# Attention rows reach the transpose through SBUF instead of DRAM, with three staging places for weights

### Which function is being tuned?

```python
h = _layernorm(x) * (1 + ca) + sa
q, k, v = (h @ W.T for W in (Wq, Wk, Wv))       # 8 heads of 128
...
logits = tanh((q.k + rel_shift(q.rel_k)) / 50) * 50
attn = softmax(logits, axis=-1)
out = einsum('bhnck,bnkhd->bnchd', attn, v_ctx)
out = out.reshape(B, nb * CHUNK, H * D)[:, :S]
x = x + ga * (out @ Wpost.T)
h = _layernorm(x) * (1 + cb) + sb
x = x + gb * (sigmoid(xr @ W_r.T) * (relu(xk @ W_k.T) ** 2 @ W_v.T))   # xr, xk: mixes of h and the row before
```

### What does the change do?

The DRAM tensor `a2d` goes. A group's rows are moved by one to three DMAs from `ao` into row-major token-tile buffers `avr`, two of them, which lie in the fourth staging buffer `st[3]`; the transposing DMA reads these. Tiles from number 56 on rotate through three staging places, and each is loaded when the tile three before it has been used.

```diff
+def av_pieces(gn):
+    b, gi, g0, nq = GRP[gn]
+    out, at, row = [], BLK[b][0] + g0, 0
+    while row < nq:
+        n = min(nq - row, 128 - at % 128)
+        out.append((row, n, at // 128, at % 128))
+        at, row = at + n, row + n
+    return out
+
+AO_DONE = [16 * sum(len(av_pieces(i)) for i in range(gn % 2, gn + 1, 2)) for gn in range(20)]
...
-    a2d = nc.dram_tensor("a2d", [T, HID], BF16, kind="Internal").ap()
...
+    avr = [st[3][:, 512 * i:512 * i + 512].bitcast(BF16) for i in range(2)]
...
     def slot_of(n):
-        return n % 8 if n < EARLY else (n - EARLY) % 4
+        return n % 8 if n < EARLY else (n - EARLY) % 3
...
     def before_in_slot(n):
-        return n - 8 if n < EARLY else (EARLY - 8 + n - EARLY if n < EARLY + 4 else n - 4)
+        return n - 8 if n < EARLY + 3 else n - 3
...
             if gn >= 2:
-                v.wait_ge(s_ao[gn % 2], 16 * (gn // 2))
+                v.wait_ge(s_ao[gn % 2], AO_DONE[gn - 2])
...
-        def store_av(gn):
-            b, gi, g0, nq = GRP[gn]
+        def move_av(gn):
             q.wait_ge(d_nrm, gn + 1)
-            q.dma_start(out=a2d[BLK[b][0] + g0:BLK[b][0] + g0 + nq, :], in_=ao[gn % 2][0:nq, :]).then_inc(s_ao[gn % 2], 16)
-
-        def load_av(tl):
+            if gn == 0:
+                q.wait_ge(d_mod, USE[("ga", 3)])
+            for row, n, tl, first in av_pieces(gn):
+                if tl >= 2 and first == 0:
+                    q.wait_ge(s_av[(tl - 2) % 3], 16 * ((tl - 2) // 3 + 1))
+                q.dma_start(out=avr[tl % 2][first:first + n, :], in_=ao[gn % 2][row:row + n, :]).then_inc(s_ao[gn % 2], 16)
+
+        def transpose_av(tl):
             gn, r = last_of(tl), ROWS[tl]
-            q.wait_ge(s_ao[gn % 2], 16 * (gn // 2 + 1))
+            q.wait_ge(s_ao[gn % 2], AO_DONE[gn])
             if gn:
-                q.wait_ge(s_ao[(gn - 1) % 2], 16 * ((gn - 1) // 2 + 1))
+                q.wait_ge(s_ao[(gn - 1) % 2], AO_DONE[gn - 1])
             if tl >= 3:
                 q.wait_ge(p_po, 2 * tl - 4)
             q.dma_start_transpose(out=avt[tl % 3][:].rearrange("p (h w) -> p h w", h=H)[:, :, 0:r],
-                                  in_=a2d[128 * tl:128 * tl + r, :]).then_inc(s_av[tl % 3], 16)
+                                  in_=avr[tl % 2][0:r, 0:1024]).then_inc(s_av[tl % 3], 16)
...
-        for n in range(56, 60):
+        for n in range(56, 59):
             stage(n)
...
-                stage(POS[(name, ct)] + 4)
+                stage(POS[(name, ct)] + 3)
...
-                store_av(gn)
+                move_av(gn)
...
-                        load_av(tl)
+                        transpose_av(tl)
```

More of the change, by code:

```diff
@@ L169, in build_program @@
     s_sh = [sem(f"shx_full{i}") for i in range(2)]
-    s_ao = [sem(f"ao_stored{i}") for i in range(2)]
+    s_ao = [sem(f"ao_moved{i}") for i in range(2)]
     s_av = [sem(f"avt_full{i}") for i in range(3)]
@@ L199, in slot_of @@
     def slot_of(n):
-        return n % 8 if n < EARLY else (n - EARLY) % 4
+        return n % 8 if n < EARLY else (n - EARLY) % 3
     def fill_of(n):
-        return n // 8 + 1 if n < EARLY else EARLY // 8 + (n - EARLY) // 4 + 1
+        return n // 8 + 1 if n < EARLY else EARLY // 8 + (n - EARLY) // 3 + 1
     def before_in_slot(n):
-        return n - 8 if n < EARLY else (EARLY - 8 + n - EARLY if n < EARLY + 4 else n - 4)
+        return n - 8 if n < EARLY + 3 else n - 3
     def xbuf(n):
```

### What did one profiled run look like?

The page is one execution under the profiler, slowest core; times in us unless marked ns, Lnnn a source line. Parts: engine busy times, 40 slices in busy tenths (PEclk is TensorE's granted clock), DMA queues, the critical chain, the costliest instruction groups (busy, mean ns, idle before and its releaser), DMA issues.

```text
span 628.6 us, 9883 instructions; the slowest of 8 cores (618.5 to 628.6 us)
## 1 busy us (share of the span) xinstructions
PE 503.6 (80%) x3006; PEld 277.2 (44%) x3032; DVE 397.7 (63%) x654; ACT 275.3 (44%) x534; POOL 66.1 (11%) x88
## 2 busy tenths in 40 slices
PE   0256668878766978978869989879797999999997
PEld 0112334544443645635536556445343454545452
DVE  0874510159954677557977767967369797877253
ACT  2043777334335755333325665334313636363521
POOL 2200100201140021001210311000010101010000
PEclk9999988779888979998999999989988999999999
DMA  6789974797376679758776467864853544302021
GB/s 212 232 249 331 345 249 141 243 283 271 121 173 228 210 195 319 261 169 291 212 227 235 110 174 235 279 234 126 184 155 138 151 138 115 138 20 102 0 102 39
DMA packets 64403, 119.98 MB, mean 191 GB/s; under 512 B 35936, under 2 KB 36384, under 8 KB 64352
## 3 DMA queue, kind: packets, MB, share of 16 engines
q1 hardware_dynamic: 62304, 114.14, 57.5%
q0 software_dynamic: 2048, 5.21, 3.3%
HBM read 89.62 MB, written 22.04 MB: 178 GB/s over the span
## 4 chain that ended last, share of the span: by engine, by line
PE 42%; DMA 23%; DVE 16%; issue 9%; ACT 5%; SPq 4%; DVEq 1%; POOL 0%; ACTq 0%; POOLq 0%
DMA a2d<-ao 7%; PE PD L422 7%; PE PAV L422 6%; PE PD L324 5%; DMA x2d<-xc 4%; PE PSC L422 4%; PE PD L413 4%; PE PD L402 3%; PE PD L334 3%; PE PAV L413 3%; ACT h L895 2%; DMA wt<-wq 2%; DVE shh L576 2%; PE PSC L413 2%; DVE wt L644 2%
## 5 line engine op out<-in xcount | busy, mean ns | idle before, releaser
L324 PE MATMUL PD<-h,wt 128*128 128x420 bf16 (+2 forms) x520 | 105.9, 360 | 8.1 <-DVE k L652 5.2
L324 PEld LDWEIGHTS PD<-h,wt 128*128 128x128 bf16 x520 | 52.0, 103 | 52.6 <-issue 18.7
L334 PE MATMUL PD<-wt,h 128*120 128x512 bf16 (+1 forms) x320 | 73.9, 386 | 0.0
L402 PE MATMUL PD<-wt,av 128*128 128x512 bf16 (+1 forms) x249 | 61.5, 394 | 13.1 <-DMA av<-a2d 11.1
L1047 POOL TENSOR_TENSOR mv<-mv,c_nh 128x1 f32<-128x1 f32 (+1 forms) x34 | 32.2, 948 | 353.9 <-DVE mv L553 342.6
L906 ACT CAST vt<-PD 120x512 bf16<-120x512 f32 (+1 forms) x40 | 23.5, 591 | 78.9 <-PE PD L334 66.5
L334 PEld LDWEIGHTS PD<-wt,h 128*120 128x120 bf16 (+1 forms) x320 | 41.5, 133 | 25.8 <-issue 1.8
L576 DVE COPY shh<-shx 112x960 bf16<-112x960 bf16 x20 | 45.1, 2253 | 7.5 <-DMA shx<-mir 5.4
L895 ACT ACTIVATE h<-PAV,col_sa,col_ca 128x128 bf16<-128x128 bf16 (+7 forms) x128 | 43.0, 455 | 11.5 <-PE PAV L299 11.3
L402 PEld LDWEIGHTS PD<-wt,av 128*128 128x128 bf16 (+1 forms) x264 | 25.6, 101 | 42.1 <-issue 17.9
L652 DVE TENSOR_SCALAR k<-PD 128x420 bf16<-128x420 f32 (+1 forms) x36 | 21.3, 600 | 32.5 <-PE PD L324 19.6
(11 more groups left out here) (148 smaller groups left out, 877.4 us busy)
## 6 DMA issues: line engine op xcount, KB each, us to landing
st<-wcol SPq DMA_DIRECT2D x24, 512.0 KB, 8.9
xc<-x_in SPq DMA_DIRECT2D x17, 512.0 KB, 4.7
x2d<-xc SPq DMA_DIRECT2D x16, 512.0 KB, 6.0
out<-st SPq DMA_DIRECT2D x16, 512.0 KB, 2.6
xt<-x_in SPq DMA_DIRECT2D x15, 512.0 KB, 10.6
st<-wk SPq DMA_DIRECT2D x12, 512.0 KB, 7.2
st<-wv SPq DMA_DIRECT2D x12, 512.0 KB, 5.5
st<-wmod SPq DMA_DIRECT2D x12, 512.0 KB, 5.9
```

Source lines behind the costliest of these rows:

```text
L324: m = t.matmul(out=ps[:, 0:n], lhsT=w[:, 1024 * ct + 128 * ot:1024 * ct + 128 * ot + 128], rhs=hb[b % 3][:, CW * ct + lo:CW * ct + lo + n] ...
L334: mm = t.matmul(out=ps[0:m, 0:512], lhsT=hb[b % 3][:, CW * ct + g0:CW * ct + g0 + m], rhs=wt[2][:, 1024 * ct + 512 * hf:1024 * ct + 512 * ...
L402: m = t.matmul(out=ps[0:r, 0:512], lhsT=avt[tl % 3][:, 128 * h:128 * h + r], rhs=wt[3][:, 1024 * h + 512 * hf:1024 * h + 512 * hf + 512], ...
```

### How fast was the old version?

| | before |
|---|---|
| median of 3 runs | 634.5 us |
| profiled execution, span of the slowest core | 628.6 us (cores 618.5 to 628.6) |
| TensorE busy, matmuls | 503.6 us (80%) |
| VectorE busy | 397.7 us (63%) |
| ScalarE busy | 275.3 us (44%) |
| share of the chain that ended last: TensorE, DMA, VectorE | 42%, 23%, 16% |
| of it, attention rows to DRAM (a2d<-ao) | 7% |
| issue to landing, median: sb and cb tiles, wpost tiles, gb and ga tiles | 8.9, 5.3, 5.9 us |
| transpose from DRAM (av<-a2d), from SBUF (q<-xn) | 3.3, 2.7 us |
| moved by DMA | 119.98 MB, mean 191 GB/s |

### What was expected?

Over the attention schedule the prediction took TensorE, in order with VectorE, and SyncE, which issues nearly every transfer in order and stands at each wait, as the bound: 634.5 - 4 + 7 = 637.5 us, range 630 to 645.

### Faster or slower?

Slower: a run takes 1.5% more time than it did.

The kernel after takes 643.4 us (median of 4 runs, 639.03 to 646.22) against 635.4 us for the kernel before beside it: a ratio of 1.0147, 95% interval 1.0094 to 1.0199. It is slower. The ratio, which is not the quotient of these two medians, makes it some 9 us (the medians are 8.0 us apart), where the prediction said 3.

The account below looks back on a forecast made before the run.

Parts of the forecast that it names:

- the shorter lead would outweigh what the new way saves: Over the attention schedule: some 7 us added by the lost staging place against some 4 us saved; slower given 0.52.
- the terms of the sum, 4 us off and 7 us on: Some 4 us less from moving attention rows inside SBUF, some 7 us more from loading weight tiles with three places.
- a run with one tile per slot (wpost, sb, gb) would lose a slot or so: In three stretches using a tile every slot, VectorE waits 2 to 3 us more each, some 7 us in all.
- the lead of 6.6 us: Time from a tile's issue to its use at one tile per slot, down from 8.8 us; landings take 5.3 to 8.9.
- runs with one tile in two slots keep 13 us of lead and lose nothing: Where the schedule uses a tile every second slot, three places still leave 13 us of lead, so no loss.
- The wait of 6.4 us: VectorE's wait in the kernel before, with four places, taken as being for sb tiles.
- the way through SBUF would save 4 us: Attention rows moved inside SBUF, not through DRAM: about half of 20 groups lie on the chain, some 4 us less.
- its doubts: Most of SyncE's wait for attention rows is queueing, which the new move inherits; move and transpose still land in series.
- its 0.5 us for a move: Estimated saving on each move of attention rows when it goes inside SBUF and not to DRAM: 0.5 us.
- its 0.6 us for a transpose: Estimated saving on each transpose when it reads SBUF: 3.3 us from DRAM, 2.7 us from SBUF for the later ones.
- one more issue in a group that crosses a tile border: On SyncE, each group whose rows cross a token-tile boundary pays one extra issue of 0.35 us.
- The strongest way to the other side: SBUF landings 2 us shorter, SyncE regains 40 us, lost place never felt: about 628 us; faster given 0.29.

### Why was the prediction right about slower and short on the size?

The kernel with three staging places and the rows moved inside SBUF took 643.4 us, 1.5% more than before, and the main cause of these 9 us is the lost staging place: each weight or modulation tile (wpost, wr, cb, sb, gb, by the matrix that it is a part of) is issued when the third tile before it has been used, not the fourth, and comes late; VectorE waits for it, TensorE waits for VectorE, and its granted clock falls. With three places alone, and the attention rows still going through DRAM, the kernel took 644.6 us, 2.0% more than before (interval 1.6 to 2.5%); with four places and the rows moved inside SBUF it took 634.8 us, 0.4% more (0.05 to 0.7%).

**That the shorter lead would outweigh what the new way saves: right.** The kernel is slower, as said with a chance of 0.52, and VectorE's mean wait for sb, cb and gb tiles rose from 4.2 to 15.9 us. But 643.4 us stands near the upper end of the range (630 to 645), and the terms of the sum, 4 us off and 7 us on, don't lead to it: the new way cost 2 us with four places where it was to save 4, and the lost place taken alone cost 12 to 13 us (644.6 against 633.0 us, 2.0%). That the time fell inside the range is in part the width of the range.

**That a run with one tile per slot (wpost, sb, gb) would lose a slot or so, 2 to 3 us, three times: mis-sized.** In the profiled executions the gb tiles alone cost 7.0 us, sb 1.9 us and wpost no more than 1. Two things were left out of the sum. The first is the queue: the lead of 6.6 us was set against the landing of the load alone, though the issue of that load stands in SyncE's queue behind a wait for another landing. A tile's way is the two in series: at the gb tiles the place was free at about 318 us, but SyncE stood 5.0 us for the moves, which had landed by 323.35, issued the transpose and then the tile at 324.7, and VectorE had it at 329.8, some 12 us after the place was free, where the lead is 6.6. With the transpose of one token tile put behind the gb loads, nothing else changed, the time from attention group 9 to group 11 (of 20), where the gb tiles are used, fell from 48.1 to 43.2 us (41.1 before the change). With another transpose and four loads of residual rows, each of which waits for a landing, put behind the loads too, and still three places, the whole kernel took 638.0 us in the place of 643.4; that edit also took 2 MB of transfers out from between the tiles, so the share of the waits alone stays open. The second is TensorE's clock: its gap at the gb tiles grew from 2.9 to 7.7 us, and in the 8 us behind the gap the granted clock was 0.64, so that eight matmuls of 512 columns took 3.62 us and not 1.89. That is 1.7 us on this group and, as an estimate from (1 - 0.64) x 8 us, some 3 us in all. The other cores have it too: over 310 to 350 us the granted clock is 0.86 or 0.87 on all eight, where it was 0.94 to 1.00. The Trainium skill ("TensorE: Matmul & The Clock Gate", Part 1) says that an idle array is clocked at half rate and returns to full rate after a busy stretch; the trace agrees, with 426 ns for a 512-column matmul right after the gap and 216 ns eight us later.

**That runs with one tile in two slots keep 13 us of lead and lose nothing: wrong.** Over the cb tiles 3.7 us were lost, and VectorE's mean wait for them rose from 0.4 to 6.7 us. A lead of 13 us was counted, but the first cb tiles aren't one in two slots: the schedule uses wr tiles in every second slot from 18 to 32 and cb tiles in every second one from 29 to 43, so slots 28 to 33 use a tile each, and the cb tiles of slots 31 and 33 are issued three slots ahead, 6.6 us. The wait of 6.4 us that the prediction read as one for sb tiles was in fact in part for cb tiles (2.4 us of it, three waits), so this stretch was short already. On top of that SyncE stands there in waits of up to 9.4 us for stored x2 rows to land and up to 7.7 us for the moves, and the loads leave between them. With some of those waits and the loads behind them put later, the time from attention group 4 to group 7, where the cb tiles are used, was 47.0 us (46.1 before the change, 49.7 after). How much of the 3.7 us is the short lead and how much the waits is not shown.

**That the way through SBUF would save 4 us: wrong in sign, though its doubts were right.** The prediction took most of the landing for queueing that the move inherits, and SyncE's mean wait for the rows indeed went only from 65.9 to 60.6 us; its 0.5 us for a move fits (4.5 us from the last issue to the transpose, 5.0 before), its 0.6 us for a transpose was 0.1 (3.2 us, 3.3 before). Its own figures don't give 4 us either: ten groups at 0.5 and 0.6 less 0.35 are 7.5. The step that failed is the price of issuing. It took 0.35 us, the figure of the store, for one more issue in a group that crosses a tile border, when every copy from SBUF to SBUF takes 0.75 us to issue: with 16 groups that cross there are 36 of them, 27 us of issuing against 7 us. With four places and the moves the kernel was 2 us slower than before, not 4 us faster. With one move per group, in a kernel that leaves the rows out of their token tiles, it was 5 us faster (628.3 us, 0.8% less), so by the times the cutting at the tile borders ate the gain, though the traces locate only a part of that. The Trainium skill ("DMA: Bandwidth & Descriptors", Anatomy of one DMA), speaking of the path through GpSimd, puts most of a transfer's fixed time down to the receipt from the memory that is written, and calls HBM the heaviest target there. The trace doesn't show much of that: the shortest landings read were 2.2 us for a store to DRAM (issued at 196.0 us, landed by 198.2) and 2.5 us for a move in SBUF (from 359.8 us in the chain).

**The strongest way to the other side, landings 2 us shorter and the lost place never felt: neither happened.** SyncE's 16 waits for the rows are 3.8 us each in the mean of the cores and were 4.1, and the lost place was felt, by 12 to 13 us when it was taken alone.

### What carries over to other kernels?

Count the lead of a prefetched tile from the moment at which its issue can leave the queue, not from the moment at which its place is free: with an in-order issuing engine every wait for a landing in front of it is added to its own landing. Count it tile by tile too, since two runs of tiles that overlap halve the lead where they do. Before a buffer is taken from the staging ring for another use, look for those waits; here putting some of them behind the loads, with the loads that they held up, gave back about half of the loss. And count what a replaced transfer costs to issue, times the number of pieces that the new layout cuts it into.

### What did the runs show of the hardware that was not expected?

- Issuing a copy from SBUF to SBUF held SyncE for 0.75 us in the median (0.55 to 0.93), a store of the same rows to DRAM for 0.35 us. It hardly fell with the size of the piece: whole groups took 0.79 us each.
- A gap of 7.7 us on TensorE cost another 3 us or so behind it, an estimate by the clock: granted clock 0.64 over the next 8 us, then 1.00.
- With three places, the way through DRAM (1.0204, interval 1.0161 to 1.0247) and that through SBUF (1.0147, 1.0094 to 1.0199) can't be told apart, and the groups' times and the whole kernel's disagree on their order. How the two halves of the change act on each other stays open.
